# Output projection of a gated delta-rule attention layer: tokens on partitions, sums of squares in 32-column tiles, the norm applied while accumulating, and two more unread TensorE products in a turn

## The chip, the cores and the metric

The kernel runs on the 8 cores of one Trainium2 chip. The cores form two dies (cores 0 to 3 and 4 to 7). Each core works on one of the 8 sequences of the batch, with the same program. A core has a matmul engine (TensorE, PE in the profile), VectorE (DVE), ScalarE (ACT), GpSimd (POOL) and SyncE (SP, which starts the transfers). Every engine works through its own list of instructions in order, and waits for the others by semaphores. The metric is the device time in microseconds (us) of the slowest core.

## What is computed

Two layers follow each other: a first one (a small recurrent attention and an FP4 feed-forward network) and a second one, "L1", with a delta-rule attention and a mixture of four experts. The change touches only the end of the attention of the second layer, cut here to what matters:

```python
# x: 1024 tokens of 128 channels on a core; 8 heads of 128 channels
q, k, v = silu(conv4(x @ Wq.T)), silu(conv4(x @ Wk.T)), silu(conv4(x @ Wv.T))
q, k = scale**2 * rmsn(q, 1e-6), scale * rmsn(k, 1e-6)
for t in tokens:                       # per head, S is 128 x 128
    S = S * exp(g_t)
    S = S + k_t * beta_t * (v_t - k_t @ S)
    o_t = q_t @ S
out = rmsn(o, 1e-5) * o_norm_w * sigmoid(x @ Wga.T @ Wgb.T)    # rmsn(t, eps) = t * rsqrt(mean(t*t) + eps)
s = out.reshape(tokens, 8 * 128) @ Wo.T                        # sum over the 8 heads
x = x + s * silu(mixture_of_experts(x))
```

The queries are not normalised ahead of the recurrence. The kernel puts their norm into that of the output: what is taken under the root is the mean of o squared plus a multiple of q squared, so both squares are summed over the 128 channels of a head.

## The kernel before, in words

All data is fp32, with 128 channels on the partitions and 1024 tokens along the free dimension, in two halves of 512 (a, b) or eight chunks of 128. After the first layer, `l1_attention` works off the 8 heads ("items") in a software pipeline. A run of the pipeline, a **turn**, is written out by hand for each engine in the table `TURN`: a plain name is a step of item i, a name with `-` finishes item i-1, a name with `+` begins item i+1. `FILL` is the list ahead of turn 0 and `LAST` that of item 7 with what is left of item 6, mixed with products of the experts. So turns 0 to 6 run by `TURN` (turn 0 without the `-` steps), and item 7 by `LAST`. A step is a few instructions with their semaphore waits, written in `step` of each engine.

The steps that the change and the prediction speak of:

- **Pa, Pk, Pq, Pv, Pg** are projections of 128x512, **L0 to L6** the levels of a tree over the tokens (products on PE, then on POOL two updates for each half and one product of the decays: L1144, L1147, L1152), **X** and **G** the products that invert the small triangular blocks, **C0 to C7** the chain over the eight chunks with the state `st` (d, s, r are products on PE; DVE makes `rt` and `st`, ACT copies `dl`).
- **M0, M2** (PE) sum squares over channels in four tiles of 32 columns that run beside each other, L0a between them. **M3** (DVE, L973 to L985) turns and finishes these sums, **Eg** (L1043, two copies into `gmt`), M4 (L990) and **Eq** (L1049, two copies into `aqk`) follow it on DVE, then C0s of the next item, the copy into `st` (L1059). **J** (POOL, L1121 to L1127) follows L0 on POOL.
- **Ba** (ACT, L740) is the first reader of Pa; a turn is measured here from one Ba to the next.
- **O** makes the head's output in PSUM, in two banks `b_o`; ACT squares it into `o2` and copies it into `osb` (L854, L856), POOL adds `q2` to `o2` (L1132).
- **N** sums the squares: PE multiplies `o2` by a matrix of 1/128, each half 128x512; ACT takes Ln and Exp (L865, L867) of 128x512, so the root stands once for each channel. **R** on DVE multiplies `osb` by it, then by the gate (L1081, L1084).
- **W** multiplies by W_o with the weights held in PE and 512 tokens moving; DVE adds the result to `s_acc` (L1097). In both, channels are on the partitions.
- **H** and `j` are products whose result nobody reads (`keep_busy`, 128x256). A turn has three, H0b, H1c and H4a.

## Time and profile before

| what | value |
|---|---|
| median of 3 runs | 596.75 us (595.71 to 596.80) |
| profiled execution, slowest core (core 2) | span 607.8 us |
| other seven cores in it | 586.4 to 601.9 us |
| PE busy, core 2 | 540.6 us (89%) |
| DVE, ACT, POOL busy | 406.1, 373.6, 297.6 us |
| chain that ended last | PE 66%, DVE 10%, ACT 5%, issue 5% |

The page gives the span of the profiled execution and no other time of it. Its cores 2 and 3 ran at a lower granted TensorE clock in the first 250 us than the other six; one plain consequence is that core 2's span is not to be set beside the median. The six others lie between 586.4 and 590.6 us, and the median of the runs is some 6 us above them. Rows of core 0 (589.5 us) are therefore used for the steady turns. Times in rows are from the start of the span.

### The profile page before, as it was taken

What the parts mean: (1) busy time and instruction counts of PE and PEld (TensorE: products, weight loads), DVE (VectorE), ACT (ScalarE), POOL (GpSimd) and SP (SyncE); (2) the same over time, 40 slices, a digit from 0 to 9 for tenths busy, and PEclk for the clock granted to TensorE, in tenths of its full rate; (3) what the DMA queues carried; (4) which work ended last, traced back from release to release, by engine and by line L of the source; (5) the groups of instructions that cost most, each with busy time, mean ns of one, the idle gap of its engine ahead of it and who ended that gap; (6) DMA issues with size and microseconds to landing.
All of it is one profiled execution on the core that took longest, in us unless ns stands there. A gap on an engine that the chain in (4) does not pass through costs nothing.

```text
span 607.8 us, 21911 instructions; the slowest of 8 cores (586.4 to 607.8 us)
## 1 busy us (share of the span) xinstructions
PE 540.6 (89%) x9535; PEld 349.2 (57%) x9535; DVE 406.1 (67%) x676; ACT 373.6 (61%) x637; POOL 297.6 (49%) x331
## 2 busy tenths in 40 slices
...
DMA packets 5376, 12.30 MB, mean 20 GB/s; under 512 B 480, under 2 KB 2592, under 8 KB 4896
## 3 DMA queue, kind: packets, MB, share of 16 engines
...
## 4 chain that ended last, share of the span: by engine, by line
PE 66%; DVE 10%; issue 5%; ACT 5%; POOL 0%; DVEq 0%; SPq 0%; ACTq 0%; POOLq 0%
PE bank L398 49%; PE wide L398 15%; DVE ks L951 2%; PE bank L403 2%; DVE st L1061 1%; DVE aw L934 1%; DVE al L937 1%; ACT at L740 1%; ACT at L808 1%; ACT aw L816 1%; DVE gm L1021 1%; DVE sumt L973 1%; DVE small L976 1%; DVE rt L1054 0%; ACT dl L846 0%
## 5 line engine op out<-in xcount | busy, mean ns | idle before, releaser
L1144 POOL TENSOR_TENSOR kq<-kq,dec 128x512 f32<-128x512 f32 x96 | 113.0, 1177 | 67.9 <-PE bank L398 65.5
L398 PE MATMUL wide<-xn,packs 128*128 128x512 f32 x128 | 73.2, 701 | 4.0 <-SPq L109 2.9
L398 PE MATMUL bank<-kq,ks 128*32 128x32 f32 (+2 forms) x2944 | 67.4, 211 | 4.7 <-POOL ks L1147 4.5
L1147 POOL TENSOR_TENSOR ks<-ks,dec 128x256 f32<-128x256 f32 x96 | 68.8, 717 | 0.0
L398 PEld LDWEIGHTS bank<-kq,ks 128*32 128x32 f32 (+1 forms) x2944 | 55.6, 121 | 22.9 <-issue 8.6
L846 ACT ACTIVATE dl<-bank 128x128 f32<-128x128 f32 x64 | 17.8, 277 | 68.2 <-PE bank L398 68.1
L1144 POOL TENSOR_TENSOR kq<-kq,al 128x512 f32<-128x512 f32 x16 | 24.8, 1549 | 62.1 <-PE bank L398 62.1
L1061 DVE SCALAR_TENSOR_TENSOR st<-st,etot,bank 128x128 f32<-128x128 f32 x48 | 16.4, 342 | 46.4 <-PE bank L398 46.4
L398 PEld LDWEIGHTS bank<-gm,akk 32*32 32x32 f32 (+1 forms) x2432 | 38.4, 116 | 15.7 <-issue 7.7
L398 PE MATMUL bank<-gm,akk 32*32 32x16 f32 (+2 forms) x2432 | 43.8, 190 | 0.3 <-issue 0.3
L398 PEld LDWEIGHTS bank<-xb,gmc 32*32 32x32 f32 (+1 forms) x2304 | 29.9, 115 | 19.9 <-issue 11.3
L398 PEld LDWEIGHTS wide<-xn,packs 128*128 128x128 f32 x128 | 25.5, 219 | 25.6 <-issue 20.2
L1132 POOL TENSOR_TENSOR o<-o,q 128x512 f32<-128x512 f32 x14 | 20.2, 1445 | 40.5 <-ACT o L854 40.5
L1054 DVE TENSOR_TENSOR rt<-vs,bank 128x128 f32<-128x128 f32 x56 | 16.1, 287 | 31.6 <-PE bank L398 31.6
L951 DVE SCALAR_TENSOR_TENSOR cq<-wide,packs,cq 128x1023 f32<-128x1023 f32 (+2 forms) x24 | 30.4, 1268 | 9.8 <-ACT cq L760 9.5
L398 PE MATMUL bank<-st,kq 128*128 128x128 f32 x112 | 27.8, 333 | 9.9 <-DVE st L1061 8.9
L398 PE MATMUL bank<-xb,gmc 32*32 32x16 f32 (+1 forms) x2304 | 34.2, 188 | 1.3 <-ACT xb L782 0.9
L951 DVE SCALAR_TENSOR_TENSOR cv<-wide,packs,cv 128x1023 f32<-128x1023 f32 (+2 forms) x24 | 30.7, 1279 | 6.6 <-ACT cv L760 6.6
L1104 POOL MEMSET akk<- 128x1024 f32 x1 | 1.0, 951 | 64.4 <-POOLq L1232 64.4
L1021 DVE COPY_PREDICATED gm<-masks,bank 128x256 f32<-128x256 uint32 x40 | 19.6, 490 | 19.1 <-PE bank L398 18.9
L398 PEld LDWEIGHTS bank<-st,kq 128*128 128x128 f32 x112 | 18.9, 201 | 22.6 <-DVE st L1061 17.4
L951 DVE SCALAR_TENSOR_TENSOR ks<-wide,packs,ks 128x1023 f32<-128x1023 f32 (+2 forms) x24 | 30.6, 1276 | 1.1 <-ACT ks L760 0.9
...
## 6 DMA issues: line engine op xcount, KB each, us to landing
...
```

The costliest lines, as they stand in the source:

```text
L398: return nc.tensor.matmul(out, lhsT, rhs, start=start, stop=stop, **tile)
L403: last = nc.tensor.transpose(chunk(out, g), chunk(src, 4 * half + g), ident)
L740: A(at[:], wide[:], ACT.Abs, bias=z).then_inc(absz, 1)
L808: A(at[:], at[:], ACT.Exp, scale=-1.0).then_inc(texp, 1)
L846: A(dl[:, c, :], b_c[:, 0:P], ACT.Copy).then_inc(dcopy, 1)
L951: V.scalar_tensor_tensor(dst, src, w, dst, ALU.mult, ALU.add).then_inc(conv, 1)
L1021: V.copy_predicated(in_chunks(first(gm[:], l), l), mask(by_row, l), in_chunks(packed(b_back[:, 0:256], l), l)).then_inc(gset, 1)
L1054: V.tensor_tensor(rt[:], chunk(vs[:, p, :], c), b_c[:, 0:P], ALU.subtract).then_inc(rsub, 1)
L1061: V.scalar_tensor_tensor(st[:, c + 1, :], st[:, c, :], etot[:, c:c + 1], b_c[:, 0:P], ALU.mult, ALU.add).then_inc(snew, 1)
L1132: G.tensor_tensor(o2[:, cols(half)], o2[:, cols(half)], q2[:, p, cols(half)], ALU.add).then_inc(oq2, 1)
L1144: G.tensor_tensor(x, x, ahead[:, part].unsqueeze(1).unsqueeze(3).to_broadcast([P, 2, n // 2, h]), ALU.mult).then_inc(lup, 1)
L1147: G.tensor_tensor(x, x, each(behind[:, part], h), ALU.mult).then_inc(lup, 1)
```

## The change

- **O** on PE, ACT stays, but POOL's addition of `q2` is gone: **N** sums `q2` and `o2` in one accumulation, each by four products of 32 columns and 256 tokens, and leaves its sums in the first 256 columns of the second bank of `b_o`.
- A new DVE step **S** turns these 128x256 sums, so that tokens lie on partitions. ACT's Ln and Exp of N then work on 128x8 instead of twice 128x512.
- **R** on DVE only multiplies by the gate, and stands ahead of L6 instead of behind Dq.
- **W**: for each chunk of 128 tokens `osb` is the held operand and W_o moves, so tokens lie on the partitions of the result: 8 products of 128x128 instead of 2 of 128x512. DVE adds each chunk to `s_acc` with its norm as a scalar per token, 8 instructions of 128x128 (`scalar_tensor_tensor`) instead of 2 of 128x512.
- In `TURN`, W moves on PE from behind L0b to before and behind G5, and two unread products, H4b and H5a, are new. `LAST` keeps the old form for item 7; there the I step turns `s_acc` back by eight products of 128x128 instead of two of 128x512.

```diff
     "pe": """L1a -C0d -C0s L1b -C1r +Pa -C1d Va H0b -C1s -C2r X1 -C2d L2a -C2s -C3r +Pk G1 -C3d L2b L3a -C3s -C4r
         -C4d H1c -C4s L3b -C5r X2 -C5d Vb -C5s +Pq -C6r L4a -C6d G2 -C6s L4b -C7r L5a -C7d X3 Pg -Oa
-        -Ob G3 +Pv L5b X4 L6a H4a G4 L6b -Na X5 -Nb G5 +M0 +L0a +M2 +L0b -Wa -Wb X6 Ka Kb G6 +M4""".split(),
+        -Ob G3 +Pv L5b X4 L6a H4a G4 L6b -N H4b X5 -Wa G5 H5a -Wb +M0 +L0a +M2 +L0b X6 Ka Kb G6 +M4""".split(),
...
-                    pe.wait_ge(oq2, upto(oq2, i, half + 1))
-                    pe.wait_ge(ocopy, upto(ocopy, i, half + 1))
-                    mm(b_o[half][:], ones_mean, o2[:, cols(half)]).then_inc(osum, 1)
...
+                    pe.wait_ge(osq, upto(osq, i))
+                    pe.wait_ge(sqr, upto(sqr, i))
+                    pe.wait_ge(ocopy, upto(ocopy, i))
+                    for n, square_of in enumerate((q2[:, p, :], o2[:])):
+                        src = square_of.rearrange("p (c j t) -> p c j t", c=CH, t=32)
+                        for j in range(4):
+                            last = mm(b_sum[32 * j:32 * j + 32, :], ones_mean[:, 0:32], src[:, :, j, :],
+                                      start=(n == 0), stop=(n == 1), tile_position=(0, 32 * j))
+                    last.then_inc(osum, 1)
...
-                    mm(b_o[half][:], packs[:, i, W_O:W_O + P], osb[:, cols(half)]).then_inc(wo, 1)
+                    pe.wait_ge(ogate, upto(ogate, i, half + 1))
+                    if half:
+                        pe.wait_ge(oturn, upto(oturn, i))
+                    for g in range(4):
+                        last = mm(chunk(b_o[half], g), chunk(osb, 4 * half + g), packs[:, i, W_O:W_O + P])
+                    last.then_inc(wo, 1)
...
+                if s == "S":
+
+                    dve.wait_ge(osum, upto(osum, i))
+                    dve.wait_ge(oln, upto(oln, i - 1))
+                    V.transpose(sumo[:], b_sum).then_inc(oturn, 1)
...
-                        V.tensor_tensor(acc, acc, b_o[half][:], ALU.add).then_inc(sacc, 1)
+                        dve.wait_ge(orstd, upto(orstd, i))
+                        for g in range(4):
+                            c = 4 * half + g
+                            last = V.scalar_tensor_tensor(chunk(s_acc, c), chunk(b_o[half], g), ro[:, c:c + 1],
+                                                          chunk(s_acc, c), ALU.mult, ALU.add)
+                        last.then_inc(sacc, 1)
...
-                if s[0] == "O":
-                    half = other(s)
-                    pool.wait_ge(osq, upto(osq, i, half + 1))
-                    G.tensor_tensor(o2[:, cols(half)], o2[:, cols(half)], q2[:, p, cols(half)], ALU.add).then_inc(oq2, 1)
```

How PE's list reads at the end of a steady turn, in the kernel before. `o,square` is N, `osb,packs` is W, `at,square` and `ar,square` are M0 and M2, `kq,ks` are levels of the tree (here L0a and L0b), `gm,akk` and `xb,gmc` are X and G, `ks` with `square` turned is K.

```order
L398 MATMUL bank<-o,square 128x512
L398 MATMUL bank<-gm,akk 64x32 x16
L398 MATMUL bank<-o,square 128x512
L398 MATMUL bank<-xb,gmc 64x32 x16
L398 MATMUL bank<-gmc,xb 32x32 x16
L398 MATMUL wide<-at,square 32x256 x4
L398 MATMUL bank<-kq,ks 32x2x16 x16
L398 MATMUL wide<-ar,square 32x256 x4
L398 MATMUL bank<-kq,ks 32x2x16 x16
L398 MATMUL bank<-osb,packs 128x512 x2
L398 MATMUL bank<-gm,akk 64x64 x8
```

The same stretch of PE's list in the changed kernel; `xn,square` is an H.

```order
L402 MATMUL bank<-q,square 32x256 x4
L402 MATMUL bank<-o,square 32x256 x4
L402 MATMUL bank<-xn,square 128x256
L402 MATMUL bank<-gm,akk 64x32 x16
L402 MATMUL bank<-packs,osb 128x128 x4
L402 MATMUL bank<-xb,gmc 64x32 x16
L402 MATMUL bank<-gmc,xb 32x32 x16
L402 MATMUL bank<-xn,square 128x256
L402 MATMUL bank<-packs,osb 128x128 x4
L402 MATMUL wide<-at,square 32x256 x4
L402 MATMUL bank<-kq,ks 32x2x16 x16
L402 MATMUL wide<-ar,square 32x256 x4
```

Both W have moved ahead of M0, L0a and M2, so these now stand behind W, N and both new H.

DVE's list at the same place in the kernel before, from Dq (`kq<-cq,al`) to the beginning of M3 (`sumt<-wide`):

```order
L962 TENSOR_TENSOR kq<-cq,al 128x1024
L1081 TENSOR_TENSOR osb<-osb,o 128x512
L1084 SCALAR_TENSOR_TENSOR osb<-gt,osb 128x512
L1081 TENSOR_TENSOR osb<-osb,o 128x512
L1084 SCALAR_TENSOR_TENSOR osb<-gt,osb 128x512
L1021 COPY_PREDICATED gm<-masks,bank 128x8x32
L1097 TENSOR_TENSOR acc<-acc,bank 128x512
L1032 COPY_PREDICATED gmc<-masks,bank 128x8x32
L1097 TENSOR_TENSOR acc<-acc,bank 128x512
L973 STREAM_TRANSPOSE sumt<-wide 128x512
```

DVE's list there in the changed kernel:

```order
L1103 SCALAR_TENSOR_TENSOR osb<-gt,osb 128x512 x2
L1017 COPY aqk<-bank 64x4x64 x2
L1109 STREAM_TRANSPOSE sumo<-bank 128x256
L982 TENSOR_TENSOR kq<-cq,al 128x1024
L1041 COPY_PREDICATED gm<-masks,bank 128x8x32
L1124 SCALAR_TENSOR_TENSOR acc<-bank,ro,acc 128x128 x4
L1052 COPY_PREDICATED gmc<-masks,bank 128x8x32
L1124 SCALAR_TENSOR_TENSOR acc<-bank,ro,acc 128x128 x4
L993 STREAM_TRANSPOSE sumt<-wide 128x512
```

The gate has moved ahead of L6's copies, the multiplications by the norm are gone, S is new, and M3 follows four short additions instead of one long one.

## Rows read from the trace of the kernel before

**Rows 1.** Cores: span from first to last instruction, mean granted TensorE clock.
```profile
core 0: 589.5 us, clock 0.959
```

**Rows 2.** Chain of waits, core 0, steady turn: start us, length us, what.
```profile
422.77 9.43 PE bank L398 x242
...
436.46 0.72 DVE sumt L973
```

**Rows 3.** Timeline of PE, core 0, end of that turn: start us, us, instruction.
```profile
424.99 0.70 PE L398 MATMUL bank<-xn,square 128*128 128x256 f32 x2
425.62 0.73 PE L398 MATMUL bank<-xb,gmc 32*32 32x16 f32 x64
...
427.29 1.13 PE L398 MATMUL bank<-o,square 128*128 128x512 f32 x2
428.34 1.12 PE L398 MATMUL bank<-gm,akk 64*64 64x32 f32 x32
...
432.13 0.64 PE L398 MATMUL wide<-at,square 128*32 128x256 f32 x8
432.58 0.45 PE L398 MATMUL bank<-kq,ks 128*32 128x32 f32 x30
...
433.69 1.98 PE L398 MATMUL bank<-osb,packs 128*128 128x512 f32 x4
435.61 1.14 PE L398 MATMUL bank<-gm,akk 64*64 64x64 f32 x16
...
439.22 0.39 PE L398 MATMUL wide<-gam,square 128*128 128x8 f32 x2 [0.37 <-DVE gam L985]
...
440.05 0.46 PE L398 MATMUL bank<-vs,gmt 128*128 128x128 f32 x2
```

**Rows 4.** Timeline of PE, core 0: first product of O, and what follows O.
```profile
416.61 0.46 PE L398 MATMUL bank<-aqk,dl 128*128 128x128 f32 x2
...
420.13 0.73 PE L398 MATMUL bank<-xb,gmc 32*32 32x16 f32 x64
```

**Rows 5.** Timeline of DVE, core 0: the state's update, and C0s in the turn of rows 3.
```profile
402.33 0.34 DVE L1061 SCALAR_TENSOR_TENSOR st<-st,etot,bank 128x128 f32<-128x128 f32 x1
...
441.40 0.29 DVE L1059 COPY st<-bank 128x128 f32<-128x128 f32 x1 [0.17 <-PE bank L398]
```

**Rows 6.** Timeline of POOL, core 0: beginning of L0 in the turn of rows 3.
```profile
433.24 1.51 POOL L1144 TENSOR_TENSOR kq<-kq,al 128x512 f32<-128x512 f32 x1 [1.86 <-PE bank L398]
```

**Rows 7.** Timelines of POOL and DVE, core 2, turn 0.
```profile
184.24 1.50 POOL L1144 TENSOR_TENSOR kq<-kq,al 128x512 f32<-128x512 f32 x1 [1.28 <-PE bank L398]
...
184.63 0.72 DVE L973 STREAM_TRANSPOSE sumt<-wide 128x512 f32<-128x512 f32 x1 [0.70 <-PE wide L398]
...
188.99 1.73 DVE L1049 COPY aqk<-aqc 64x512 f32<-64x512 f32 x2
```

**Rows 8.** Timelines of POOL and DVE, core 5, turn 0.
```profile
177.21 1.51 POOL L1144 TENSOR_TENSOR kq<-kq,al 128x512 f32<-128x512 f32 x1 [3.67 <-PE bank L398]
...
178.30 0.72 DVE L973 STREAM_TRANSPOSE sumt<-wide 128x512 f32<-128x512 f32 x1 [1.92 <-PE wide L398]
...
182.42 1.83 DVE L1049 COPY aqk<-aqc 64x512 f32<-64x512 f32 x2
```

**Rows 9.** Timeline of PE, core 0, turn 0: G5.
```profile
175.09 1.12 PE L398 MATMUL bank<-xb,gmc 64*64 64x32 f32 x32 [0.69 <-DVE gmc L1037]
```

**Rows 10.** Timelines of PE and ACT, core 0, LAST: Na, and the copy of half b.
```profile
527.22 1.12 PE L398 MATMUL bank<-o,square 128*128 128x512 f32 x2
...
527.75 0.60 ACT L856 ACTIVATE osb<-bank 128x512 f32<-128x512 f32 x1
```

**Rows 11.** Core 5, stretches: length, busy PE, PEld, DVE, ACT, POOL, PEclk, DMA, GB/s.
```profile
338.00:340.00 2.00, 1.90 (x37) 1.57 (x38) 0.94 (x3) 1.98 (x3) 2.00 (x3) 0.71 0.02 4
340.00:342.00 2.00, 2.00 (x3) 0.67 (x2) 1.93 (x4) 0.71 (x2) 2.00 (x3) 0.50 0.00 0
342.00:344.00 2.00, 2.00 (x12) 1.49 (x10) 1.26 (x2) 0.96 (x2) 2.00 (x3) 0.94 0.00 0
```

More of the change, by code:

```diff
@@ L133 @@
         -C4d H1c -C4s L3b -C5r X2 -C5d Vb -C5s +Pq -C6r L4a -C6d G2 -C6s L4b -C7r L5a -C7d X3 Pg -Oa
[L134 removed]
+        -Ob G3 +Pv L5b X4 L6a H4a G4 L6b -N H4b X5 -Wa G5 H5a -Wb +M0 +L0a +M2 +L0b X6 Ka Kb G6 +M4""".split(),
     "act": """-C0d Sv e3 L1 -C1d +Ba +Ue -C2d +Ul X1 -C3d H +Pk Va -C4d L2 +F h4 -C5d L3 +Sk X2 Vb -C6d +Pq L4
[L136 removed]
+        -C7d +Z X3 Pg -Oa +Sq e5 -Ob +Pv L5 X4 +Q L6a L6b X5 -N h6 X6 Ka Kb G6""".split(),
     "dve": """-C0s -C1r G0 Y0 L0 -C1s -C2r L1 -C2s -C3r +E -C3s G1 -C4r +T01 -C4s +T02 -C5r +T03 L2 Y1 -C5s -C6r
[L138 to L140 removed]
+        L3 -C6s G2 -C7r +T11 Y2 +T12 +T13 L4 +D G3 +Sq Y3 +T21 L5 +T22 G4 +T23 Y4 -Ra -Rb L6a L6b
+        -S +Dq G5 -Wa Y5 -Wb +M3 Eg +M4 Eq""".split(),
+    "pool": """L1a L1b L2a L2b L3a L3b L4a L4b L5a L5b L6a L6b +L0a +L0b +J""".split(),
 }
@@ L152 @@
         -C4r G1 -C4d Va L3b -C4s X2 -C5r L4a -C5d G2 -C5s L4b -C6r Vb -C6d X3 -C6s L5a z0 L5b -C7r G3 -C7d u16
-        Pg -Oa X4 -Ob G4 -Na u17 d16 -Nb u18 X5 L6a L6b u19 d17 G5 -Wa d18 u20 X6 -Wb Ka u21 Kb d19 u22 G6 d20
+        Pg -Oa X4 -Ob G4 -N u17 d16 u18 X5 L6a L6b u19 d17 -Wa G5 d18 u20 -Wb X6 Ka u21 Kb d19 u22 G6 d20
         C0d d21 C0s z1 u23 C1r u24 C1d l4 C1s u25 C2r d22 C2d d23 C2s u26 C3r d24 C3d l5 C3s u27 l6 C4r u28 C4d
@@ L157 @@
     "act": """-C0d L1 -C1d -C2d X1 H h7 -C3d L2 Sv -C4d Va y0 X2 L3 -C5d -C6d Vb X3 L4 -C7d Pg -Oa X4 z0 v16 -Ob
-        L5 z1 v17 e8 -Na v18 L6a X5 v19 e9 L6b -Nb v20 Ka v21 X6 Kb w4 G6 v22 C0d v23 C1d v24 C2d v25 w5 m4 v26
+        L5 z1 v17 v18 L6a X5 v19 e9 -N L6b v20 Ka v21 X6 Kb w4 G6 v22 C0d v23 C1d v24 C2d v25 w5 m4 v26
         C3d m5 v27 m6 C4d C5d v28 Oa v29 C6d v30 v31 m7 e10 w6 Na C7d w7 Ob Nb h11 y1""".split(),
     "dve": """-C0s -C1r G0 -C1s Y0 -C2r L0 -C2s -C3r L1 -C3s -C4r G1 -C4s L2 Y1 -C5r L3 -C5s G2 -C6r Y2 -C6s L4
-        -C7r G3 Y3 G4 Y4 L5 -Ra L6a G5 -Rb Y5 -Wa Eg -Wb L6b Eq C0s C1r C1s C2r C2s C3r C3s C4r C4s C5r C5s C6r
+        -C7r G3 Y3 G4 Y4 L5 -Ra -Rb -S L6a G5 Y5 -Wa Eg -Wb L6b Eq C0s C1r C1s C2r C2s C3r C3s C4r C4s C5r C5s C6r
         z1 ra C6s C7r s1 Ra s2 rb Rb Wa Wb""".split(),
-    "pool": """L1a L1b L2a L2b L3a L3b L4a L4b L5a L5b -Oa -Ob L6a L6b""".split(),
+    "pool": """L1a L1b L2a L2b L3a L3b L4a L4b L5a L5b L6a L6b""".split(),
 }
@@ L313, in l1_attention @@
         osq = sem("osq", 2)
-        oq2 = sem("oq2", 2)
-        osum = sem("osum", 2)
-        oln = sem("oln", 2)
-        orstd = sem("orstd", 2)
-        ogate = sem("ogate", 4)
+        osum = sem("osum", 1)
+        oturn = sem("oturn", 1)
+        oln = sem("oln", 1)
+        orstd = sem("orstd", 1)
+        ogate = sem("ogate", 2)
+        last_sum, last_ln, last_rstd, last_norm = (sem("last_" + n, 0) for n in ("sum", "ln", "rstd", "norm"))
         wo = sem("wo", 2)
@@ L860, in step @@
                     A(y_out[:, cols(half)], y_out[:, cols(half)], ACT.Silu).then_inc(ysilu, 1)
-                if s[0] == "N":
+                if s[0] == "N" and is_last(i):
                     half = other(s)
-                    act.wait_ge(osum, upto(osum, i, half + 1))
-                    sums_of = (norm_last if is_last(i) else b_o)[half]
-                    A(o2[:, cols(half)], sums_of[:], ACT.Ln, bias=epsc[:, 0:1]).then_inc(oln, 1)
-                    act.wait_ge(oln, upto(oln, i, half + 1))
-                    A(o2[:, cols(half)], o2[:, cols(half)], ACT.Exp, scale=-0.5).then_inc(orstd, 1)
+                    act.wait_ge(last_sum, half + 1)
+                    A(o2[:, cols(half)], norm_last[half][:], ACT.Ln, bias=epsc[:, 0:1]).then_inc(last_ln, 1)
+                    act.wait_ge(last_ln, half + 1)
+                    A(o2[:, cols(half)], o2[:, cols(half)], ACT.Exp, scale=-0.5).then_inc(last_rstd, 1)
+                elif s[0] == "N":
+                    act.wait_ge(oturn, upto(oturn, i))
+                    act.wait_ge(sacc, upto(sacc, i - 1))
+                    A(ro[:], sumo.rearrange("p (c m) -> p c m", m=32)[:, :, 0], ACT.Ln,
+                      bias=epsc[:, 0:1]).then_inc(oln, 1)
+                    act.wait_ge(oln, upto(oln, i))
+                    A(ro[:], ro[:], ACT.Exp, scale=-0.5).then_inc(orstd, 1)
             act.preload_act_table_set("natural_log_exp_and_others")
@@ L1089, in step @@
                     dve.wait_ge(wo, upto(wo, i, half + 1))
-                    acc, y = s_acc[:, cols(half)], y_out[:, cols(half)]
+                    y = y_out[:, cols(half)]
                     if is_last(i):
@@ L1096, in step @@
                     else:
-                        V.tensor_tensor(acc, acc, b_o[half][:], ALU.add).then_inc(sacc, 1)
+                        dve.wait_ge(orstd, upto(orstd, i))
+                        for g in range(4):
+                            c = 4 * half + g
+                            last = V.scalar_tensor_tensor(chunk(s_acc, c), chunk(b_o[half], g), ro[:, c:c + 1],
+                                                          chunk(s_acc, c), ALU.mult, ALU.add)
+                        last.then_inc(sacc, 1)
             turns("dve", step)
```

32 lines of the change are left out of this document (14 added, 18 removed).

## The prediction

> **What bounds the kernel now.** I read the cores first [rows 1]: core 0 has a span of 589.5 us at a mean granted clock of 0.959, where the page's core 2 has 607.8. The median of the runs, 596.75, is 7.25 us above the one and 11 below the other, so core 0 stands nearer to what is measured. The sum below is made in core 0's trace, as a difference, and that difference is put on the median.
>
> Then the chain of waits of core 0 [rows 2]. At the end of a steady turn it is PE without a gap, for instance 9.43 us with 242 instructions from 422.77, and then DVE from 436.46 (M3). Between them lies what the change touches. PE's timeline [rows 3] shows why: N, X5, N, G5, then M0 to L0b, then W from 433.69 to 435.61. DVE can add W only then, and M3, though its sums from M2 have been there since before W, stands behind both additions in DVE's list. From M3 the chain goes by Eg to C0d (440.05 in rows 3), to C0s, to the write of `st` at 441.40 [rows 5], to C1r, Pa, C1d and Ba. Behind it these steps wait only for each other; so I take **the write of `st`** as the gate of the turn: later there by some amount, the turn is longer by that amount.
>
> **PE, steady turn.** From the first N to X6 it now takes 435.61 - 427.29 = 8.32 us [rows 3].
> - N leaves: the first takes 428.34 - 427.29 = 1.05, the second the same: -2.10.
> - The new N is two groups of four 32-column products of 256 columns. M0 is exactly one such group: 432.58 - 432.13 = 0.45 [rows 3]. Two give +0.90; M0's own record (0.64) bounds them at 1.28, two perfectly streamed ones at about 0.86.
> - H4b and H5a: H4a takes 425.62 - 424.99 = 0.63 between two groups of small products [rows 3]. H4b stands like that, 0.63. H5a is followed by products of the same 128x128 form; I take 0.53. Their floor is half of a 512-column N without its change of form, 0.43 each.
> - W: from 1.92 to 8 products of 128x128. O is 15 such products, (420.13 - 416.61)/15 = 0.235 each [rows 4]. 8 x 0.235 = 1.88. Wa now stands alone between two small-tile groups, so it pays a change of form at both ends. I take 1.08 for Wa and 0.97 for Wb, 2.05 in all; bounds 1.80 and 2.20.
>
> The sum is 8.32 - 2.10 + 0.90 + 1.16 - 1.92 + 2.05 = 8.41: PE's list gets neither shorter nor longer (+0.1; -0.35 to +0.4 by the ends above that can hold together). What changes is the order. M0 started at 432.13 and had 4.84 us of work ahead of it; now it has N 0.90, H4b 0.63, X5 1.06, Wa 1.08, G5 1.68, H5a 0.53, Wb 0.97 = 6.85, so M0 starts at 434.14, **2.01 us later**, and L0a and M2 with it.
>
> The Trainium skill, TensorEngine Tiling (Array Packing), Key Properties, says that a change of tiling mode drains TensorE. By that rule splitting N and W among X5 and G5 costs more changes of form than two W in a row; the trace agrees, since H4a's 0.63 and O's 0.235 for a quarter of N's columns are both above pure streaming, and these prices are already in the rows.
>
> **DVE, steady turn.** The two multiplications by the norm go, S comes, W's additions become 8 short instructions. One of that form (`st` update) takes 0.34 [rows 5], at most 1.37 for four. None of this binds ahead of M3: PE's G5 ends at 434.14 - 0.97 - 0.53 = 432.6, and behind it DVE has two masked copies (an estimate of 0.4 each) and the eight additions, 1.1 to 1.4 for each four, so it is through at 435.6 to 436.2. S is ahead of Dq in DVE's list and long done when PE reaches Wb, which waits for it; R is done when PE reaches Wa. The wait of N for both halves costs nothing here, since PE works through G3 to L6b behind O. ScalarE loses four long instructions, but the chain does not pass through them: at nothing. The cover is the PE stretch of rows 2; if it were gone, N's Ln and Exp would be the next thing late, and they are now tiny.
>
> **POOL and the new collision.** POOL begins L0 when L0a is done: 433.24 [rows 6]. Now it is 433.24 + 2.01 = 435.25. Its own additions of `q2` are gone, but it was idle 1.86 ahead of L0 anyway: no gain. M3 began 3.22 us behind POOL's start (436.46 - 433.24), so that POOL was nearly through with L0 when DVE's small steps, Eg and Eq came. Now M3 begins when M2 is done, about 0.4 us behind POOL's start. Turn 0 has no W, so there the trace of before already shows this order, on all eight cores. On core 2 POOL starts at 184.24, M3 at 184.63 (0.39 behind), and Eq, which is two copies between SBUF tiles, starts at 188.99 and takes 1.73 until 190.72 [rows 7]: 6.48 behind POOL's start. On core 5 M3 starts 1.09 behind (178.30 against 177.21), and Eq ends at 182.42 + 1.83 = 184.25, 7.04 behind [rows 8]. DVE's copies, scaling steps and the gamma product end there with POOL's instructions, one at a time. C0s, the write of `st`, stands behind Eq on DVE.
>
> So in a steady turn `st` can be written at 435.25 + 6.5 = 441.75, against 441.40 before. PE alone would let it be earlier: without its wait for M3 of 0.37 at M4 [rows 3], and with 0.1 more work, C0d would come at 439.8 instead of 440.05. The term is **+0.35 us for each of the 6 steady turns, +2.1**. Its ends: M0 0.35 earlier or 0.4 later, that is 0 to +0.75, or 0 to +4.5 in six turns.
>
> The Trainium skill (SBUF — State Buffer, "SBUF: two separate sides") says that VectorE and GpSimd share a pair of ports under an exclusive lock: an instruction of DVE that has two SBUF inputs or runs in a two-port mode and one of GpSimd exclude each other for their whole length. By that rule W's additions, which read PSUM, are not held, but Eg and Eq are, and moving L0 on top of them costs; without it the steady turn would gain 0.25 and the sum would be about 1.5 below the median plus the other terms. Rows 7 and 8 agree with the lock.
>
> **Turn 0.** It has no N and no W, only the two new H. PE waits 0.69 ahead of G5 there [rows 9], for DVE's turn of `gm`; H4b goes into that gap for the most part, but X5 ends 0.6 later and its copy by ACT then decides, so about +0.33 is left of H4b, and H5a adds 0.53: **+0.9** (0.4 to 1.2).
>
> **LAST.** N of item 6 now needs both halves copied. PE reaches N at 527.22 and the copy of half b runs from 527.75 for 0.60 [rows 10], so PE, which did Na first, stands for 1.1 us. Behind it are queued u17, d16, u18, X5 and all the rest of PE's list. Against this N is 2.0 - 0.9 shorter. Wa and Wb are no longer than before to 0.15. ACT saves a table load and long Ln and Exp, so gelu v18, for which u19 waited, is no longer late. Then I, eight 128x128 products for two of 512 columns: half of them is under the final norm, the other costs 0.1. Sum **+0.4** (-0.3 to +1.0).
>
> **Sum.** +2.1 + 0.9 + 0.4 = +3.4 us: 596.75 + 3.4 = **600.1 us**. By the ends of the terms the likeliest case lies between 597 and 603.
>
> **Rivals.**
> 1. **The collision does not hold in steady turns.** If DVE's instructions win the ports at other moments than in turn 0, M3's earlier start pays: C0d goes to 439.8, `st` 0.25 earlier; with PE's sum at its low end 0.6 earlier. Six turns give -1.5 to -3.6, with +1.3 of turn 0 and LAST 594.4 to 596.6. For it: M3 now starts 0.8 earlier than before. Against it: all eight turn-0 traces show the holds. Chance 0.27; half of it ends faster by over 0.2%.
> 2. **M3 is late as well.** If DVE's eight additions go at 0.34 each and DVE stands 0.2 more for POOL, M3 starts over 1 us behind POOL's start and core 5's pattern comes: 435.25 + 7.04 = 442.3, +0.9 a turn, +5.4 + 1.3 = 603.4 us. It decides from a distance of about 1 us on. Chance 0.12.
> 3. **The clock.** W was dense PE work between L0b and X6; now the stretch from M0 to C0d holds only small products. Core 5 shows the price: at the same place of a steady turn the granted clock fell to 0.50 [rows 11], that is to 1.2 GHz, and over these 6 us PE lost 2 x (0.29 + 0.50 + 0.06) = 1.7 us. One more on the slowest core gives 601.8, two 603.5. Chance 0.13. The two H could also remove one: 598, chance 0.05, inside the range.
> 4. The likeliest case: 0.43.
>
> **Chances.** About 0.2% (1.2 us) is what a measurement of this kernel can tell from no change, so the borders are 595.6 and 597.9. Faster: half of rival 1 and a little of the removed clock fall, 0.17. Same: the other half of rival 1, the low end of the likeliest, the rest: 0.21. Slower: 0.62. The range from 595.0 to 603.5 leaves out the better end of rival 1 and the worse ends of 2 and 3, about 2 in 10.
>
> **What would show it.** Right: in a steady turn M0 starts 2 us later after the first N than before, POOL's L0 starts with it, M3 follows within 0.5 us, Eq takes over 1.5 us, and `st` is written 6.5 us after POOL's start; ACT's Ln and Exp are short and on no chain; a turn from Ba to Ba is 0.3 to 0.4 us longer than in the trace of before. Wrong: Eq at 1.2 us with C0s idle ahead (rival 1), M3 a microsecond behind POOL (rival 2), granted clock at 0.50 on several cores at the M3 of steady turns (rival 3), PE idle ahead of Wa for R, or N and H longer than priced.

## The result, and the profile of the changed kernel

The changed kernel takes 616.41 us (median of 4 runs, 615.60 to 617.14), beside 596.62 for the kernel before (4 runs of the same session, 595.71 to 596.80). The ratio is 1.034, 95% interval [1.032, 1.037]: slower, as forecast, but by 19.8 us instead of 3.4, and outside the range. In some executions of these kernels the cores of one die have a lower granted clock and the time is some per cent longer; all times, medians and ratios here are of the other executions (the 621 us that the expectation of run 8 names is a median of both kinds).

In the list of the cores, all eight have got longer, core 0 from the 589.5 us at 0.959 of [rows 1] to

```profile
core 0: 615.1 us, clock 0.931
```

The end of a steady turn is nearly what the prediction says. The same stretch of PE's timeline as [rows 3], core 0 of the changed kernel (start us, length us, instruction):

```profile
443.32 0.64 PE L402 MATMUL bank<-q,square 128*32 128x256 f32 x8
...
444.32 0.70 PE L402 MATMUL bank<-xn,square 128*128 128x256 f32 x2
444.95 1.12 PE L402 MATMUL bank<-gm,akk 64*64 64x32 f32 x32
446.00 1.16 PE L402 MATMUL bank<-packs,osb 128*128 128x128 f32 x8
447.09 1.12 PE L402 MATMUL bank<-xb,gmc 64*64 64x32 f32 x32
...
448.77 0.70 PE L402 MATMUL bank<-xn,square 128*128 128x256 f32 x2
449.30 1.05 PE L402 MATMUL bank<-packs,osb 128*128 128x128 f32 x8
450.29 0.64 PE L402 MATMUL wide<-at,square 128*32 128x256 f32 x8
...
451.85 1.14 PE L402 MATMUL bank<-gm,akk 64*64 64x64 f32 x16
```

From N to M0 it is 450.29 - 443.32 = 6.97 us (forecast 6.85), from N to X6 8.53 (forecast 8.41, before 8.32). Here are the beginning of L0 on POOL, and M3, Eq and the write of `st` on DVE, the rows that answer to [rows 6] and [rows 5]:

```profile
451.40 1.50 POOL L1169 TENSOR_TENSOR kq<-kq,al 128x512 f32<-128x512 f32 x1 [5.70 <-PE bank L402]
```
```profile
451.69 0.72 DVE L993 STREAM_TRANSPOSE sumt<-wide 128x512 f32<-128x512 f32 x1
...
455.83 2.05 DVE L1069 COPY aqk<-aqc 64x512 f32<-64x512 f32 x2
457.91 0.29 DVE L1079 COPY st<-bank 128x128 f32<-128x128 f32 x1
```

M3 is 0.29 us behind POOL's start, Eq is held, and `st` is written 6.51 us behind POOL's start. In all the steady turns of this trace the distance is 6.50 to 6.52 us.

What the prediction did not look at comes **behind** `st`, at the beginning of the turn. There DVE has three long instructions in a row, each with two inputs in SBUF, which make `aw` and `al`; the table calls them **E**. Here are E, POOL's list beside it and PE's wait ahead of C4r, which needs the update of `st` that stands behind E on DVE, first in the kernel before, core 0 (a stretch that the prediction read only for its update of `st`, [rows 5]):

```profile
398.60 1.22 DVE L934 SCALAR_TENSOR_TENSOR aw<-aw,at 128x1024 f32<-128x1024 f32 x1
399.92 1.23 DVE L937 TENSOR_TENSOR al<-al,aw 128x1024 f32<-128x1024 f32 x1
401.19 1.23 DVE L940 TENSOR_TENSOR al<-al,ar 128x1024 f32<-128x1024 f32 x1
```
```profile
398.05 0.68 POOL L1147 TENSOR_TENSOR ks<-ks,dec 128x256 f32<-128x256 f32 x1
401.45 1.97 POOL L1144 TENSOR_TENSOR kq<-kq,dec 128x512 f32<-128x512 f32 x1 [2.72 <-PE bank L398]
```
```profile
402.72 0.49 PE L398 MATMUL bank<-st,kq 128*128 128x128 f32 x2 [0.68 <-DVE st L1061]
```

and then in the changed kernel, core 0:

```profile
410.82 1.30 DVE L954 SCALAR_TENSOR_TENSOR aw<-aw,at 128x1024 f32<-128x1024 f32 x1
412.23 1.50 DVE L957 TENSOR_TENSOR al<-al,aw 128x1024 f32<-128x1024 f32 x1
413.76 2.14 DVE L960 TENSOR_TENSOR al<-al,ar 128x1024 f32<-128x1024 f32 x1
```
```profile
411.00 1.66 POOL L1172 TENSOR_TENSOR ks<-ks,dec 128x256 f32<-128x256 f32 x1
413.67 1.15 POOL L1169 TENSOR_TENSOR kq<-kq,dec 128x512 f32<-128x512 f32 x1 [1.02 <-PE bank L402]
414.78 1.65 POOL L1172 TENSOR_TENSOR ks<-ks,dec 128x256 f32<-128x256 f32 x1
```
```profile
416.21 0.49 PE L402 MATMUL bank<-st,kq 128*128 128x128 f32 x2 [1.94 <-DVE st L1081]
```

Before, POOL had finished level 2, half a, at 398.73, just as E began, and half b came so late that E was nearly through. Now POOL, whose L0 began 2 us later and which works through L0, J and level 1 without a gap, is still in that half, and the instructions take turns: POOL's `ks` ends at 412.66, DVE's second 1.07 us later; that makes DVE's second late enough for POOL's next `kq` (413.67) to come ahead of DVE's third. E takes 5.07 us instead of 3.81, from 410.82 to 415.90, and PE stands 1.94 us ahead of C4r, where it stood 0.68 before. I call such an E *held*.

The Trainium skill (SBUF — State Buffer, "SBUF: two separate sides") says that a DVE instruction with two SBUF inputs and a GpSimd instruction that reads SBUF exclude each other: whichever starts first has the shared pair of ports for its whole length. The rows agree: DVE's second and third end 1.07 and 1.08 us behind the POOL instruction beside them (each is 1.23 long when free), POOL's two `ks` 0.54 and 0.53 us behind DVE's (0.68 when free).

And behind that wait the granted clock falls. Stretches of core 0, changed kernel (start:end, length, busy PE, PEld, DVE, ACT, POOL, then PEclk, DMA, GB/s):

```profile
414.00:416.00 2.00, 0.27 (x2) 0.08 (x1) 2.00 (x2) 1.85 (x5) 2.00 (x2) 1.00 0.00 0
416.00:418.00 2.00, 1.41 (x6) 0.90 (x7) 2.00 (x4) 0.39 (x2) 1.92 (x4) 0.88 0.00 0
418.00:420.00 2.00, 2.00 (x37) 1.50 (x36) 1.41 (x3) 1.98 (x3) 1.10 (x2) 0.50 0.00 0
420.00:422.00 2.00, 2.00 (x69) 1.95 (x69) 2.00 (x5) 0.67 (x2) 1.43 (x3) 0.50 0.03 8
422.00:424.00 2.00, 2.00 (x8) 1.48 (x7) 1.03 (x3) 2.00 (x7) 0.00 (x0) 0.50 0.00 0
```

PE then works at 1.2 GHz for some 6.8 us. With a loss counted as length times (1 - granted clock) this fall is 3.4 us. In turns 1 to 5 the eight cores lose 78 us at this place (10 to 20 us behind Ba): 26 of the 30 turns with a held E lose clock there, and none of the 10 with a free one.

**Where the 20 us are.** The spans of the two traces differ by 22.3 us in the mean. I cut each core's trace at Ba and take means, before over cores 0, 1 and 4 to 7, after over all eight:

| stretch | before | after | difference |
|---|---|---|---|
| turn 0 | 49.7 | 49.2 | -0.5 |
| turns 1 to 5, each | 51.3 | 54.1 | +2.8, together +13.9 |
| from Ba of item 7 to C0s of LAST | 47.9 | 51.8 | +3.9 |
| LAST, from its C0s to its second write of `st` | 57.0 | 62.1 | +5.1 |

The 2.8 us of a turn are three things. A **quiet turn**, with a free E and no fall of the clock, is 51.5 us in the mean (10 turns, 51.4 to 51.8), before 51.1 (27 turns, 50.6 to 52.2): +0.4, or +0.8 between the shortest two. In 30 of the 40 turns E is held, 1.27 each: +0.95. What is left, some 1.1 to 1.5, I put down to the clock: a core loses 11.5 us in turns 1 to 5 by the count above, before 1.1.

### The profile page after: what moved, and what is told of

Read it like the earlier page. It is cut to its first block and busy times, and to the rows that moved or that the text cites. A ratio compares the mean times of both kernels' runs of the same rounds, so it can differ in the third digit from the quotient of the medians.

```text
span 615.1 us, 22345 instructions; the slowest of 8 cores (606.3 to 615.1 us)
## 1 busy us (share of the span) xinstructions
PE 532.8 (87%) x9743; PEld 361.5 (59%) x9743; DVE 422.4 (69%) x711; ACT 356.2 (58%) x621; POOL 275.0 (45%) x317
## 5 line engine op out<-in xcount | busy, mean ns | idle before, releaser
L1169 POOL TENSOR_TENSOR kq<-kq,dec 128x512 f32<-128x512 f32 x96 | 111.5, 1161 | 127.1 <-PE bank L402 125.0
L1172 POOL TENSOR_TENSOR ks<-ks,dec 128x256 f32<-128x256 f32 x96 | 72.6, 756 | 0.0
L1169 POOL TENSOR_TENSOR kq<-kq,al 128x512 f32<-128x512 f32 x16 | 26.3, 1645 | 80.5 <-PE bank L402 80.5
L1041 DVE COPY_PREDICATED gm<-masks,bank 128x256 f32<-128x256 uint32 x40 | 19.5, 487 | 19.8 <-PE bank L402 19.8
L402 PE MATMUL bank<-xn,square 128*128 128x256 f32 x86 | 31.4, 451 | 1.2 <-ACT kq L715 0.7
L402 PE MATMUL bank<-rt,gmt 128*128 128x128 f32 x112 | 28.2, 336 | 3.1 <-DVE rt L1074 3.1
```

What stands on the lines that cost most here:

```text
L402: return nc.tensor.matmul(out, lhsT, rhs, start=start, stop=stop, **tile)
L1041: V.copy_predicated(in_chunks(first(gm[:], l), l), mask(by_row, l), in_chunks(packed(b_back[:, 0:256], l), l)).then_inc(gset, 1)
L1169: G.tensor_tensor(x, x, ahead[:, part].unsqueeze(1).unsqueeze(3).to_broadcast([P, 2, n // 2, h]), ALU.mult).then_inc(lup, 1)
L1172: G.tensor_tensor(x, x, each(behind[:, part], h), ALU.mult).then_inc(lup, 1)
```

## The experiments

For each run: in turns 1 to 5 of the profiled execution (8 cores, 40 turns) how many had E held, the shortest turn and the mean turn, and the clock loss of a core as above. The median of the kernel before lay between 594.6 and 595.5 us in the sessions of the experiments (in that of runs 11 and 12 it is one execution, 594.8). Runs 3, 11 and 12 have too few executions for a median, so each is given.

| kernel | us | ratio, 95% interval | E held | shortest, mean turn | clock loss |
|---|---|---|---|---|---|
| before (six cores) | 596.6 | | 0 | 50.6, 51.3 | 1.1 |
| changed | 616.4 | 1.034 [1.032, 1.037] | 30 | 51.4, 54.1 | 11.5 |
| 1 W late | 607.9 | 1.022 [1.015, 1.029] | 6 | 51.7, 53.0 | 4.3 |
| 2 no H | 609.1 | 1.023 [1.018, 1.029] | 5 | 50.7, 53.4 | 11.3 |
| 3 before, L0 late | 612.1, 615.3 | | 18 | 51.8, 54.6 | 12.4 |
| 4 before, two H | 608.2 | 1.022 [1.016, 1.029] | 4 | 51.7, 53.0 | 4.3 |
| 5 short POOL | 602.4 | 1.014 [1.009, 1.018] | 0 | 51.4, 52.2 | 2.4 |
| 6 filled wait | 612.3 | 1.031 [1.026, 1.036] | 35 | 51.5, 53.4 | 3.0 |
| 7 W late, no H | 602.1 | 1.011 [1.007, 1.016] | 0 | 51.0, 51.8 | 2.6 |
| 8 as 3, short POOL | 606.6 | 1.019 [1.015, 1.024] | 0 | 51.8, 53.2 | 6.2 |
| 9 N between X5 and G5 | 610.2 | 1.026 [1.023, 1.028] | 0 | 52.2, 53.9 | 9.0 |
| 10 as 9, N later in LAST | 610.1 | 1.026 [1.023, 1.028] | 0 | 52.1, 53.8 | 7.9 |
| 11 Q behind X5 | 598.2, 599.1, 606.8 | | 1 | 51.0, 51.6 | 1.1 |
| 12 changed, Q behind X5 | 616.5, 617.2, 617.5 | | 30 | 51.4, 54.1 | 11.5 |
| 13 gate behind Dq | 593.4 | 0.998 [0.996, 1.000] | 0 | 49.9, 51.0 | 3.8 |
| 14 as 13, N early | 596.1 | 1.003 [1.000, 1.005] | 0 | 50.5, 51.2 | 1.5 |
| 15 as 13, one H | 594.4 | 0.998 [0.996, 1.001] | 0 | 49.9, 50.7 | 2.4 |

### 1 and 2: the order of W, and the two H

```diff
-        -Ob G3 +Pv L5b X4 L6a H4a G4 L6b -N H4b X5 -Wa G5 H5a -Wb +M0 +L0a +M2 +L0b X6 Ka Kb G6 +M4""".split(),
+        -Ob G3 +Pv L5b X4 L6a H4a G4 L6b -N H4b X5 G5 H5a +M0 +L0a +M2 +L0b -Wa -Wb X6 Ka Kb G6 +M4""".split(),
```

> The changed kernel with one move undone: on TensorE both W stand behind L0b again, as before the change; N, S, the new additions and both new H stay. Collision theory: GpSimd's L0 starts about 2 us earlier in a turn, over 3 us ahead of M3, the three E instructions of VectorE take 3.7 us again instead of 5.0, TensorE's gap ahead of C4r is 0.7 instead of 1.9 us, and the granted clock stays at 2.4 GHz in the steady turns but for a fall or two. A turn is 51 to 52 us, the kernel 598 to 603 us. Rival (less dense TensorE work after N and W changed their form lets the clock fall by itself): clock loss in the steady turns stays near 10 to 19 us a core and the time above 610 us.

Run 2 leaves the order alone and takes out the two unread products:

```diff
+        -Ob G3 +Pv L5b X4 L6a H4a G4 L6b -N X5 -Wa G5 -Wb +M0 +L0a +M2 +L0b X6 Ka Kb G6 +M4""".split(),
```

> The changed kernel without its two new unread products H4b and H5a. Collision theory: L0 starts 1.2 us earlier in a turn than in the changed kernel, still 0.9 us later than before the change; M3 still follows it at 0.3 us, so Eg and Eq are still held; whether E is still held decides: if it is, falls of the clock stay and the time is 608 to 615 us; if the 1.2 us free E, it is 595 to 602 us. Rival (the clock falls for want of TensorE work, and H holds it up): more falls, over 617 us.

Each gives back some 7 to 8 us, and neither is near the kernel before; run 1 missed the 598 to 603 us expected. With W late E is free from turn 2 on. Without H it is free too in 35 of the 40 turns (M3 0.7 us behind POOL's L0), and yet the clock loss is as high as in the changed kernel: two thirds of it (61 of 90 us over the eight cores, in the changed kernel 14 of 92) now lie at the end of the turn, around C0d to Pa. So the clock does not fall for the held E alone, and the H do keep it up there.

### 3 and 4: one part alone, in the kernel before

Run 3 changes nothing of the kernel before but where L0 stands:

```diff
-        -Ob G3 +Pv L5b X4 L6a H4a G4 L6b -Na X5 -Nb G5 +M0 +L0a +M2 +L0b -Wa -Wb X6 Ka Kb G6 +M4""".split(),
+        -Ob G3 +Pv L5b X4 L6a H4a G4 L6b -Na X5 -Nb G5 +M0 +M2 -Wa -Wb +L0a +L0b X6 Ka Kb G6 +M4""".split(),
```

> The kernel before with one move: on TensorE L0a stands behind both W instead of between M0 and M2, nothing else changed, so GpSimd's L0 starts 2.4 us later in a turn and TensorE's work is the same to the instruction. Collision theory: E is held (over 1 us longer), TensorE's gap ahead of C4r is near 2 us, the granted clock falls to 1.2 GHz behind it in most turns, and the kernel takes 610 to 618 us although N, W and H are the old ones. Rival (form of N and W, or the two H, are the cause): 597 to 600 us.

With the old N, R and W, the same E and the same wait of PE are there (core 1; DVE, then PE, then two stretches as above):

```profile
248.10 1.50 DVE L937 TENSOR_TENSOR al<-al,aw 128x1024 f32<-128x1024 f32 x1
249.64 2.14 DVE L940 TENSOR_TENSOR al<-al,ar 128x1024 f32<-128x1024 f32 x1
```
```profile
252.09 0.49 PE L398 MATMUL bank<-st,kq 128*128 128x128 f32 x2 [1.94 <-DVE st L1061]
```
```profile
252.00:254.00 2.00, 1.52 (x7) 1.00 (x8) 2.00 (x4) 0.51 (x3) 1.92 (x4) 0.99 0.00 0
254.00:256.00 2.00, 2.00 (x56) 1.49 (x59) 1.56 (x4) 1.98 (x3) 1.26 (x2) 0.50 0.00 0
```

A later L0 alone, with not one product more or less, makes the kernel before nearly as slow as the changed one. All 18 turns with a held E lose clock behind it. But the later L0 does more than that: Eg and Eq are now held too, and the shortest turn is 51.8 us instead of 50.6.

Run 4 puts the two H into the kernel before, H4b behind Na and H5a behind G5:

> The kernel before with only the two unread products H4b (behind Na) and H5a (behind G5) added. Their price where TensorE binds is 0.5 to 0.6 us each, seven turns: 7 to 8 us, 604 us. L0, W and M3 all move together by 1.1 us, so M3 stays 3.2 us behind GpSimd's start and E is not held, if what counts is the distance between W's end and L0. If E is held here too, what counts is the time of L0 in the turn against Ba, and the time is above 608 us.

It costs 13 us, more than the 7 to 8 expected. The shortest turn is 51.7 instead of 50.6 us: the two products are not hidden and cost 1.1 us, much as the prediction priced them (1.16). The rest is 4 turns held and a clock loss of 4.3. The parts don't add up: runs 3 and 4 alone already come to more than the whole change.

Which turns are held follows from a distance that the prediction had worked out, that from POOL's start of L0 to the write of `st`. In runs 1 and 4 it is 6.5 us only at the end of turn 0, which has the new H and no W, and only turn 1 has held E; elsewhere it is 7.8 us or more. In run 2 it is 6.55 us in five turns, and these five are held. Over all traces here no E is held in any of the 415 steady turns behind a distance of 7.07 us or more; behind one of 6.5 us it is in 129 of 185 (runs 5 and 8, which cut POOL's list, left out).

### 5 and 8: taking POOL's lateness away

Half b of level 1 on POOL is cut to 8 of its blocks, which takes some 2 us out of POOL's list ahead of level 2 (the updates left out are missing in the output). PE's list and all waits stay.

```diff
+                    m = n // 2
+                    if l == 1 and half and i < ITEMS - 1:
+                        m = 8
+                        part = slice(half * (n // 2), half * (n // 2) + m)
...
-                    G.tensor_tensor(x, x, ahead[:, part].unsqueeze(1).unsqueeze(3).to_broadcast([P, 2, n // 2, h]),
+                    G.tensor_tensor(x, x, ahead[:, part].unsqueeze(1).unsqueeze(3).to_broadcast([P, 2, m, h]),
```

> The changed kernel, with PE's list untouched, but POOL's updates of half b of level 1 of the tree narrowed to 8 of their blocks in turns 0 to 6 (some 2 us of POOL's work left out; the output is not right). POOL is then through with level 2, half a, when DVE begins E. Theory (the late POOL list collides with E, and the wait behind it lets the clock fall): E goes back from 5.07 to 3.81 us in the steady turns, PE's wait ahead of C4r from 1.94 to 0.7, the granted clock no longer falls behind it, a steady turn is 51.4 to 52.5 us, total 601 to 606 us. Rival (the clock falls since the new N and W leave PE less dense work, wherever E stands): E is 3.81, but the falls stay, turns 53 to 56, total 609 to 613.

POOL's `ks` of level 2 (core 3) now ends at 191.26, 0.09 us into E, and E is as before:

```profile
190.59 0.67 POOL L1176 TENSOR_TENSOR ks<-ks,dec 128x256 f32<-128x256 f32 x1
194.02 1.97 POOL L1173 TENSOR_TENSOR kq<-kq,dec 128x512 f32<-128x512 f32 x1 [2.76 <-PE bank L402]
```
```profile
191.17 1.22 DVE L954 SCALAR_TENSOR_TENSOR aw<-aw,at 128x1024 f32<-128x1024 f32 x1
192.50 1.23 DVE L957 TENSOR_TENSOR al<-al,aw 128x1024 f32<-128x1024 f32 x1
193.76 1.23 DVE L960 TENSOR_TENSOR al<-al,ar 128x1024 f32<-128x1024 f32 x1
```

No turn is held, 28 of 40 turns are quiet and lie between 51.4 and 51.8 us, PE's wait ahead of C4r is 0.68 us again, no clock is lost behind E, and the time is 602.4 us, some 13 less. This decides for the collision with E as the main cause. `st` is still written 6.5 us behind POOL's start, so that distance alone does no harm. What is left, 7.3 us above the kernel before of that session, is a mean turn of 52.2 us instead of 51.3, and LAST: 63.0 us in this trace, against 57.0 before and 62.1 in the changed kernel. So what LAST costs does not come from a held E.

Run 8 is the same cut in the kernel of run 3:

> The kernel before with L0 behind W (the earlier run: 621 us, E held at 5.07 in every second turn), now also with POOL's updates of half b of level 1 narrowed to 8 blocks in turns 0 to 6 (the output is not right). If the collision of POOL's later list with E and the waits behind it are the cause, E is 3.81 everywhere, turns 51.3 to 52.5, total 598 to 606. If L0 behind W costs for another reason, turns stay at 53 to 57 and the total is above 612.

E is free, and 5.5 us or more go against run 3, but the mean turn stays at 53.2 and the clock loss at 6.2, at the end of the turn. The total is just above what I expected: the later L0 has a second cost there.

### 6: does the wait let the clock fall?

```diff
-    "pe": """L1a -C0d -C0s L1b -C1r +Pa -C1d Va H0b -C1s -C2r X1 -C2d L2a -C2s -C3r +Pk G1 -C3d L2b L3a -C3s -C4r
+    "pe": """L1a -C0d -C0s L1b -C1r +Pa -C1d Va H0b -C1s -C2r X1 -C2d L2a -C2s -C3r +Pk G1 -C3d L2b L3a -C3s H1x H1y -C4r
```

> The changed kernel with two more unread products of 128x256 ahead of C4r, in the wait of PE for DVE's E and the update of the state. They need 2 x 0.5 us, and the wait is 1.94 us long where E is held. E stays at 5.07. Theory that the idle time of PE there is what lets the clock fall: the falls at 10 to 20 us behind Ba go (76 us of 92 over the 8 cores), total 606 to 610. Rival, that E's hold alone makes the loss and the clock falls for something else: falls as before, total 616 to 618.

E stays held in 35 turns. PE's wait is half filled, and the clock stays up in 31 of them (core 1; PE, then stretches):

```profile
247.48 1.03 PE L402 MATMUL bank<-xn,square 128*128 128x256 f32 x4
249.59 0.49 PE L402 MATMUL bank<-st,kq 128*128 128x128 f32 x2 [1.07 <-DVE st L1081]
```
```profile
248.00:250.00 2.00, 0.93 (x5) 0.41 (x3) 2.00 (x3) 1.22 (x5) 2.00 (x3) 1.00 0.00 0
250.00:252.00 2.00, 1.62 (x39) 1.09 (x38) 1.76 (x4) 1.02 (x3) 1.87 (x3) 1.00 0.00 0
```

The clock loss falls from 11.5 to 3.0 us a core, behind E from 78 to 14 us over the eight. Held turns without a fall take 52.7 to 53.6 us, in the mean 53.1, where the changed kernel has 52.7 (a quiet one and 1.27 of E); so the two products cost some 0.4 a turn themselves. The total of 612.3 is above the 606 to 610 expected: the clock comes back, but E is now held in 35 turns, LAST is no shorter (62.1 us), and the net gain is 2 to 4 us.

### 7, 9 and 11: what the shorter list is worth

```diff
+        -Ob G3 +Pv L5b X4 L6a H4a G4 L6b -N X5 G5 +M0 +L0a +M2 +L0b -Wa -Wb X6 Ka Kb G6 +M4""".split(),
```

> The changed kernel with both W behind L0b, as in the kernel before, and without H4b and H5a. L0 then starts earlier than in the kernel before, nothing collides, and PE's list is 1.1 us shorter a turn than before. If only the collision and the two H cost anything: turns of 50 to 51 us and 590 to 597 in all. If the new, shorter N and the shorter PE list let the clock fall: E at 3.81 and yet falls at C0d to Pa in many turns, as in the run without H, total 600 to 608.

Here nothing is held and PE's list is about a microsecond shorter than before, yet the shortest turn is 51.0 us and the total 602.1, above the 590 to 597 that nothing but the collision and the two H would have given. PE's timeline (core 5) has a new wait, ahead of G5:

```profile
377.79 1.12 PE L402 MATMUL bank<-xb,gmc 64*64 64x32 f32 x32 [0.99 <-ACT xb L795]
```

Run 9 puts N there to fill it:

> The changed kernel without H4b and H5a, with both W behind L0b and with N between X5 and G5. The run with W behind L0b, no H and N ahead of X5 gave 602.1 us: nothing collided there, but PE waited 0.99 us ahead of G5 for ACT's copy of X5, which ate the shorter list. If this wait is the reason why the shorter N brings nothing, N now fills it, a quiet turn falls from 51.0 to 50.0 or 50.3 us, total 593 to 598. If the wait only moves ahead of X5 (for DVE's copy behind G4), turns stay at 51, total 599 to 603. If the clock falls more often, 602 to 608.

That was wrong, and told the cause. The wait grew to 2.04 us. PE and ACT of core 0:

```profile
333.24 1.12 PE L402 MATMUL bank<-xb,gmc 64*64 64x32 f32 x32 [2.04 <-ACT xb L795]
```
```profile
331.33 1.06 ACT L846 ACTIVATE q<-cq 128x1024 f32<-128x1024 f32 x1 [5.01 <-PE bank L402]
...
332.82 0.37 ACT L795 ACTIVATE xb<-bank 128x256 f32<-128x256 f32 x1
```

Behind the wait the clock fell in most turns, for instance

```profile
336.00:338.00 2.00, 2.00 (x53) 1.52 (x44) 0.00 (x0) 0.00 (x0) 1.69 (x2) 0.50 0.03 8
```

The cause is Q. The change had PE's N read `q2` itself, so ACT's Q, which writes that buffer, now waits for N (`osum`) where it waited for POOL's early addition, and the copies of L6 and X5 stand behind it. In the changed kernel H4b and Wa cover this: X5's copy ends at 446.50 and G5 begins at 447.09. Run 10 had tried LAST in the same kernel:

> The same, and in LAST N stands behind u17 and d16 instead of ahead of them, so that PE does not stand the 1.1 us for the copy of half b of osb. If that wait is on the path of the end, 0.5 to 1.1 us less than the run beside it; if LAST is set by something else there, no difference (within 0.5 us).

610.1 us: the wait ahead of N in LAST is not on the path of the end to within what the runs can tell. Run 11 takes this LAST too and moves Q:

```diff
-        -C7d +Z X3 Pg -Oa +Sq e5 -Ob +Pv L5 X4 +Q L6a L6b X5 -N h6 X6 Ka Kb G6""".split(),
+        -C7d +Z X3 Pg -Oa +Sq e5 -Ob +Pv L5 X4 L6a L6b X5 +Q -N h6 X6 Ka Kb G6""".split(),
```

> The kernel of the last run (no H4b and H5a, W behind L0b, N between X5 and G5, N later in LAST), with one change on ACT: Q, the square of q into q2, goes from ahead of L6a to behind X5. In the changed kernel Q waits for N (its buffer q2 is what N reads), and the copies of L6 and X5 stand behind it in ACT's list; in the last run PE waited 2.04 us ahead of G5 for them, in the one before 0.99, and the clock fell there. Theory: with Q out of the way PE has no wait there, the turn gets shorter with PE's list, quiet turns 49.7 to 50.4 us, total 588 to 595. Rival, that the shorter, less dense list alone lets the clock fall: quiet turns short but falls behind M0 to Pa in half of them, total 596 to 604.

The wait ahead of G5 and nearly all of the clock loss are gone; the time is 598.2 and 599.1 us, and 606.8 in the profiled execution, in which cores 0 and 1 took 604 to 605 us at a clock of 0.92 and the other six 592 to 595. The expected 588 to 595 was missed. The shortest turn is still 51.0: now PE waits ahead of L0a, for Dq on DVE, which the change had put behind R and S and which ends at 382.09 (core 5; DVE, then PE):

```profile
380.92 1.17 DVE L982 TENSOR_TENSOR kq<-cq,al 128x1024 f32<-128x1024 f32 x1
```
```profile
382.19 0.54 PE L402 MATMUL bank<-kq,ks 128*32 128x32 f32 x30 [0.78 <-issue]
```

Run 12 moved Q alone in the changed kernel:

> The changed kernel with that one change alone: Q behind X5 on ACT. In its trace X5's copy ends at 446.50 and PE begins G5 at 447.09 behind Wa, so that H4b and Wa cover Q's wait for N. If that is right, nothing changes: E held at 5.07, falls as before, 614 to 618. If Q's wait is a hidden cause of the loss, 605 or less.

616.5, 617.2 and 617.5 us, 30 held turns: as expected, Q's wait costs nothing there.

### 13 to 15: a version that is not slower

```diff
-        L3 -C6s G2 -C7r +T11 Y2 +T12 +T13 L4 +D G3 +Sq Y3 +T21 L5 +T22 G4 +T23 Y4 -Ra -Rb L6a L6b
-        -S +Dq G5 -Wa Y5 -Wb +M3 Eg +M4 Eq""".split(),
+        L3 -C6s G2 -C7r +T11 Y2 +T12 +T13 L4 +D G3 +Sq Y3 +T21 L5 +T22 G4 +T23 Y4 L6a L6b
+        +Dq -Ra -Rb -S G5 -Wa Y5 -Wb +M3 Eg +M4 Eq""".split(),
```

> The kernel of the eleventh run (no H4b and H5a, N between X5 and G5, W behind L0b, Q behind X5) with one change on DVE: R and S, the multiplication by the gate and the turn of the sums, go behind Dq, as R stood in the kernel before. In the eleventh run a quiet turn took 51.0 us although PE's list is about a microsecond shorter than before: PE stood 0.79 us ahead of L0a for DVE's Dq, which ended at 382.1. Theory: the shorter forms of N and W pay nothing as long as DVE's list is what PE waits for; with Dq first PE has no such wait, a quiet turn is 50.0 to 50.4 us, total 589 to 595. Rival, that the time then goes into another wait (W for R, or POOL's L0 on E) or into falls of the granted clock: total 595 to 602.

PE now goes from G5 to L0a without a wait (core 3):

```profile
371.80 1.12 PE L402 MATMUL bank<-xb,gmc 64*64 64x32 f32 x32
...
373.47 0.64 PE L402 MATMUL wide<-at,square 128*32 128x256 f32 x8
373.93 0.45 PE L402 MATMUL bank<-kq,ks 128*32 128x32 f32 x30
```

The shortest turn is 49.9 us, 0.7 below the kernel before, and the time 593.4 us at a ratio of 0.998 [0.996, 1.000], some 21 us below the changed kernel and not surely below the one before. N back ahead of X5:

> The same, but N ahead of X5 as in the changed kernel, so that S, Ln and Exp come earlier and G5 stands directly behind X5. If X5's copy is what PE then waits for, some 0.5 us a turn more than in the run beside it (592 to 599).

0.5 us more in the shortest turn, as expected, and 0.2 in the mean one. One unread product in PE's wait ahead of C2r:

> The kernel with the gate behind Dq, with one more unread product of 128x256 ahead of C2r, where PE stands 0.44 us in each turn, and 0.94 in some, for DVE's update of the state. In that kernel the granted clock still fell at 3 to 9 us behind Ba in some turns (some 17 us of loss over the 8 cores). If unread work placed in a wait holds the clock, these falls go, a quiet turn is at most 0.1 us longer, total 590 to 594, 1 to 2 us below the run before it. If not, 594 to 597.

The loss at 3 to 9 us behind Ba fell from 17 to 5 us over the eight cores and the mean turn from 51.0 to 50.7, but the total, 594.4 at 0.998 [0.996, 1.001], shows no gain over run 13, against what was expected.

## Why the prediction was wrong

**Right.** The order at the end of the turn and its prices: M0 later by 2.1 us (2.01), PE's sum 8.53 (8.41), H4b 0.63 and H5a 0.53 to the hundredth, N 1.00 for 0.90, Wb and Wa 0.99 and 1.09. M3 0.3 us behind POOL's start, Eq held, `st` at 6.5. A quiet turn is longer by 0.4 us in the mean; forecast 0.35. The rival that the collision would not hold fell, and so did the one that M3 is late as well.

**The step that failed** is the sentence on the gate: "Behind it these steps wait only for each other; so I take the write of `st` as the gate of the turn". POOL's list is not among these steps. It was priced where it begins, against Eg and Eq, and not followed on through J and level 1 to level 2, where it meets E. The distance was there to be read: in the trace before POOL had finished level 2, half a, at 398.73 and E began at 398.60, so there was no room for a POOL list that is later against DVE. Turn 0 of that trace even shows the held E, on all eight cores (4.9 to 5.9 us), and on core 0 the granted clock is at 0.50 by its end; there (DVE's third, then POOL beside it):

```profile
147.34 2.05 DVE L940 TENSOR_TENSOR al<-al,ar 128x1024 f32<-128x1024 f32 x1
```
```profile
146.19 2.13 POOL L1144 TENSOR_TENSOR kq<-kq,dec 128x512 f32<-128x512 f32 x1
```

Run 5 shows that this collision is the main cause, and run 3 that a later L0 is enough to bring it about. It is worth 0.95 us in a mean turn by itself, and with the clock that falls behind it some 13 us.

**The clock** was a rival with a chance of 0.13 and a price of one or two falls, 1.7 to 3.4 us. It did fall, but mostly not there and far more often: 28 of the 40 turns lose clock, 92 us in all, of which 78 behind the wait ahead of C4r, which the prediction did not have, and 14 at C0d to Pa, just behind the stretch that it named. The step that was mis-sized is "One more on the slowest core gives 601.8, two 603.5". A wait of PE that comes back in each turn must be priced once for each turn. Run 2 bears out what that rival said of the end of the turn, where only small products stand now.

**Turn 0** was forecast at +0.9 and measured -0.5, within the scatter of its cores (46.4 to 51.1 us). **LAST** was forecast at +0.4. Its first part, the stand ahead of N, was right: PE waits 1.14 us ahead of N, and from G4, behind O, to d21, behind C0d, it is 24.3 us against 23.5 (+0.8, core 0). But LAST begins behind turn 6, and there C1r follows C0s directly: PE waits 1.12 us ahead of it instead of 0.38, on every core, and a core loses 7.5 us of clock in this stretch instead of 4.3. In run 7, with LAST as in the changed kernel but L0 early, its stretch is 59.5 us instead of 62.1 (before 57.0); so about half of the 5 us seems to belong to the late `st` that turn 6 leaves behind. No run takes the rest apart.

**ScalarE** "at nothing" missed Q's new wait for N. It cost nothing in the changed kernel, as run 12 shows, but only since H4b and Wa cover it; so of the PE stretch of [rows 2], which the prediction called the cover, it is these two steps that count.

What stays open, beside LAST: by how much each fall at the end of the turn hangs on M0's place and how much on the shorter N and W. Runs 2, 8 and 9 have such falls in different orders, and no run takes the forms apart, since the new W needs the new N.
